# A graph network of four layer kinds: node work of the gated layers moved into the edge loop of VectorE, and a dense conversion shared by three engines

**Trace summary.** The page is one execution under the profiler, slowest core; times in us unless marked ns, Lnnn a source line. Parts: engine busy times, 40 slices in busy tenths (PEclk is TensorE's granted clock), DMA queues, the critical chain, the costliest instruction groups (busy, mean ns, idle before and its releaser), DMA issues. The chain is left out here.

```text
span 3549.3 us, 75248 instructions
## 1 busy us (share of the span) xinstructions
PE 2930.9 (83%) x19033; PEld 2422.0 (68%) x19033; DVE 2191.6 (62%) x4918; ACT 1754.3 (49%) x2930; POOL 2166.1 (61%) x2148
## 2 busy tenths in 40 slices
PE   5888888798886888887799999678888857888884
PEld 3776766344455777886588888568777846777874
DVE  6999987661123555555766666766666666666665
ACT  4777775998862222223244444433433334444443
POOL 5777776001003777775477777367777736777774
PEclk9999999899996999998899999899999978989887
DMA  3444443000004766774799999488888828878782
GB/s 124 124 120 123 121 114 89 1 0 0 9 21 136 218 209 212 216 215 127 226 324 325 326 322 325 142 273 258 267 258 261 263 92 285 260 258 262 257 262 86
DMA packets 432230, 666.67 MB, mean 188 GB/s; under 512 B 70790, under 2 KB 206152, under 8 KB 431897
## 3 DMA queue, kind: packets, MB, share of 16 engines
q1 hardware_dynamic: 338970, 420.29, 35.7%
q0 software_dynamic: 93184, 245.50, 23.7%
HBM read 533.99 MB, written 131.53 MB: 188 GB/s over the span
## 5 line engine op out<-in xcount | busy, mean ns | idle before, releaser
L878 POOL DMA_INDIRECT g_in_rows<-t,g_in_idx x1664 | 1659.5, 997 | 674.3 <-issue 468.6
L1336 ACT ACTIVATE g_in_sig<-g_in_new 128x512 f32<-128x512 f32 x416 | 262.4, 631 | 1192.6 <-DVE g_in_new L1473 1185.8
L1373 PE MATMUL g_in_new<-g_in_dst_rows,g_in_onehot_t 128*128 128x256 f32 x1664 | 545.4, 411 | 92.2 <-ACT g_in_onehot_t L1324 88.0
L1473 DVE TENSOR_TENSOR g_in_new<-g_in_new,g_in_rows 128x512 f32<-128x512 f32 x416 | 286.5, 689 | 377.1 <-DMA g_in_rows<-t,g_in_idx 339.9
L1494 POOL DMA_INDIRECT e_in_rows<-t,all_src x416 | 423.8, 1019 | 128.0 <-issue 125.6
L952 PE MATMUL g_in_sum<-g_in_onehot,g_in_sig 128*128 128x64 f32 x3328 | 448.6, 279 | 0.0
L952 PE MATMUL g_in_sum<-g_in_onehot,g_in_gated 128*128 128x64 f32 x3328 | 428.9, 273 | 4.9 <-DVE gated_in_acc L979 4.9
L1376 PEld LDWEIGHTS g_in_new<-all_mats,g_in_e 128*128 128x128 f32 x2496 | 404.8, 204 | 38.9
L952 PEld LDWEIGHTS g_in_sum<-g_in_onehot,g_in_gated 128*128 128x128 f32 x3328 | 416.9, 197 | 5.3 <-DVE g_in_gated L1477 4.9
L952 PEld LDWEIGHTS g_in_sum<-g_in_onehot,g_in_sig 128*128 128x128 f32 x3328 | 413.9, 196 | 0.0
L1376 PE MATMUL g_in_new<-all_mats,g_in_e 128*128 128x128 f32 x2496 | 404.7, 288 | 0.0
(11 more groups left out here) (241 smaller groups left out, 4536.8 us busy)
## 6 DMA issues: line engine op xcount, KB each, us to landing
g_in_new_in<-new SPq DMA_DIRECT2D x416, 256.0 KB
new<-g_in_new_t SPq DMA_DIRECT2D x312, 256.0 KB
g_in_e_in<-in_attr_t SPq DMA_DIRECT2D x208, 256.0 KB
g_in_e_in<-e SPq DMA_DIRECT2D x208, 256.0 KB
e_in_attr<-in_attr SPq DMA_DIRECT2D x104, 256.0 KB
g_in_rows<-t,g_in_idx POOLq DMA_INDIRECT x1664
g_in_dst_rows<-t_dst SPq DMA_DIRECT2D x832, 32.0 KB
e<-g_in_e SPq DMA_DIRECT2D x104, 256.0 KB
```

The source lines that it names most:

```text
L878: pool.indirect_dma_start(out=rows[:, u, q, :], out_offset=None, in_=table, in_offset=bass.IndirectOffsetOnAxis(ap=idx[:, u * T + q:u * T ...
L1336: act.activation(sig[:, j.two], new[:, j.two], ACT.Sigmoid).then_inc(s_sig, 1)
L1373: pe.matmul(ps_new[j.two][:, 2 * n * P:2 * (n + 1) * P], onehot_t[:, j.two, n * P:(n + 1) * P], dst_rows[:, j.slot, :], start=True, stop=F ...
L1473: dve.tensor_tensor(new[:, j.two], edge_terms, rows[:, u, :, 0:P], ALU.add).then_inc(s_new, 1)
```

**Old kernel.**

| | before |
|---|---|
| median of 3 runs | 3542.74 us (3541.03 to 3549.64) |
| profiled execution, its time / span | 3551.53 / 3549.3 us |
| TensorE matmul busy | 2930.9 us (83%) |
| VectorE (DVE) | 2191.6 us (62%) |
| GpSimd (POOL) | 2166.1 us (61%) |
| ScalarE (ACT) | 1754.3 us (49%) |

**Reference program.**

```python
# mean layer: h = segment_sum(h[src], dst) / max(deg, 1); x = x + relu(h @ W + b)
# sum layer: u = segment_sum(h[src] + e_ij, dst); x = x + layernorm(relu(u @ W1 + b1) @ W2 + b2 + h) * gamma + beta
h = h @ W_emb_h + b_emb_h                      # the gated layers
e = e @ W_emb_e + b_emb_e
for l in range(4):
    h_in, e_in = (h, e)
    Ah, Bh, Dh, Eh = (h @ M[l] + b for each of Aw, Bw, Dw, Ew)
    Ce = e @ Cw[l] + Cb[l]
    e_new = Dh[src] + Eh[dst] + Ce
    sigma = sigmoid(e_new)
    num = segment_sum(sigma * Bh[src], dst)
    den = segment_sum(sigma, dst)
    h_new = _bn(Ah + num / (den + 1e-06), gh[l], bh[l])   # mean and variance over all nodes
    e_new = _bn(e_new, ge[l], be[l])                      # over all edges
    h = h_in + relu(h_new)
    e = e_in + relu(e_new)
return x + h
```

**Change tried.** In the gated layers of the fast path `gates_with_nodes` takes the place of `edges_gates` and `nodes_after_gates`. Edges being sorted, the first nodes of the accumulator are complete while later edges are still on their way: in each round of four groups from the fourth on, VectorE finishes one tile of 128 nodes (add epsilon, reciprocal, times num, plus the own term, statistics), one or two short instructions per group. The own term Ah is made for all nodes at the start of the layer and kept in SBUF. After the edges, 192 columns are left, then the statistics, the update of `h`, the next table (four banks, 16 stage slots) and last the edge statistics, all in the same block. A reciprocal on VectorE replaces ScalarE's Ln and Exp with its correction. The start of the program also tests that tiles are complete in time, else the general path is taken.

In the mean layer GpSimd converts four of 13 pairs of count tiles; in the sum layer GpSimd converts three and VectorE two; the short tasks of the sum layer are spread more finely between the pairs.

The diff, cut to its core (what is left of `gates_with_nodes` is the edge loop of `edges_gates`, unchanged, and `NextTable` is the table of before with 16 slots):

```diff
+LAG = 3
+EARLY = R - LAG
+REST = NP - EARLY * P
...
+            reached = first[:].rearrange("p (r u) -> p r u", u=U)[:, LAG - 1:R - 1, U - 1]
+            then(dve.scalar_tensor_tensor(out=late[:], in0=k.codes[0:1, 0:EARLY], scalar=float(P), in1=reached, op0=ALU.mult, op1=ALU.subtract))
...
+            then(dve.tensor_reduce(misses[:], before[:], AX_X, ALU.max))
+            dve.tensor_tensor(misses[0:1, :], misses[0:1, :], late_any[:], ALU.max).then_inc(s_miss, 1)
...
         n = c * PAIRS + p
+        if p in self.by_scalar:
+            part, of = counts_of(self.k, c, p)
+            wait(act, self.s_used, n - self.SLOTS + 1)
+            act.activation(self.moving[:, n % self.SLOTS, 0:of, 0:size(c)], part, ACT.Copy).then_inc(self.s_by_scalar, 1)
...
+        dve.tensor_copy(self.moving[:, n % self.SLOTS, 0:of, 0:size(c)], part).then_inc(self.s_by_vector, 1)
+    def gpsimd(self, pool, c, p):
+        n = c * PAIRS + p
+        part, of = counts_of(self.k, c, p)
+        wait(pool, self.s_used, n - self.SLOTS + 1)
+        pool.tensor_copy(self.moving[:, n % self.SLOTS, 0:of, 0:size(c)], part).then_inc(self.s_by_pool, 1)
...
+        if p in self.by_vector:
+            pe.wait_ge(self.s_by_vector, c * len(self.by_vector) + self.by_vector.index(p) + 1)
+        elif p in self.by_pool:
+            pe.wait_ge(self.s_by_pool, c * len(self.by_pool) + self.by_pool.index(p) + 1)
+        else:
+            pe.wait_ge(self.s_by_scalar, c * len(self.by_scalar) + self.by_scalar.index(p) + 1)
...
-        dense = Dense(t, k, k.h_in, ps_sum)
+        dense = Dense(t, k, k.h_in, ps_sum, [], [2, 5, 8, 11])
...
+        @block.gpsimd
+        def _(pool):
+            for c in range(NCH):
+                for p in dense.by_pool:
+                    dense.gpsimd(pool, c, p)
...
-        dense = Dense(t, k, k.h_out, ps_sum)
+        dense = Dense(t, k, k.h_out, ps_sum, [3, 7], [2, 6, 10])
...
+            for c in range(NCH + 2):
+                for p in range(PAIRS):
+                    if c < NCH and p in dense.by_pool:
+                        dense.gpsimd(pool, c, p)
+                    if p == 3:
+                        scaled(c - 2)
+                    if p == 7:
+                        lifted(c)
...
-                for q in range(4):
-                    act.wait_ge(s_up, 4 * c + q + 1)
-                    wait(act, s_down, c)
-                    act.activation(hid[:, q, 0:size(c)], ps_hid[q % 2][:, 0:size(c)], ACT.Relu, bias=col(k, COLS["b1"] + q)).then_inc(s_relu, 1)
+                act.wait_ge(s_up, 4 * c + q + 1)
+                wait(act, s_down, c)
+                act.activation(hid[:, q, 0:size(c)], ps_hid[q % 2][:, 0:size(c)], ACT.Relu, bias=col(k, COLS["b1"] + q)).then_inc(s_relu, 1)
...
-                    if p == 2:
-                        up(c - 1)
+                    if 2 <= p < 6:
+                        up(c - 1, p - 2)
...
-                    if p == 8:
+                    if p == 9:
                         down(c - 1)
...
-                dve.wait_ge(s_lifted, NCH)
+                dve.wait_ge(s_lifted, c + 1)
...
-            def staged(c):
-                if not 0 <= c < NCH:
-                    return
-                if len(tiles_of(c)) == TC:
+            def staged(c, i):
...
+                for p in range(PAIRS):
+                    if c < NCH and p in dense.by_vector:
+                        dense.vector(dve, c, p)
...
+                    if 10 <= p:
+                        staged(c - 3, p - 10)
...
+class NodeTiles:
...
+    def columns(self, i):
+        return bass.ds(i * P, P)
+    def products(self, pe, banks):
+        for c in range(NCH):
+            wait(pe, self.s_ah, c - len(banks) + 1)
+            pe.matmul(banks[c % len(banks)][:, 0:size(c)], mat(self.k, LAYER_MATS + 5 * self.layer + 3), chunk(self.k.h, c),
+                      start=True, stop=True).then_inc(self.s_a, 1)
+    def kept(self, act, banks):
+        for c in range(NCH):
+            act.wait_ge(self.s_a, c + 1)
+            act.activation(chunk(self.ah, c), banks[c % len(banks)][:, 0:size(c)], ACT.Identity,
+                           bias=col(self.k, LAYER_COLS + 5 * self.layer)).then_inc(self.s_ah, 1)
+    def add_eps(self, dve, i, at, n, s_acc, added):
+        dve.wait_ge(s_acc, added)
+        wait(dve, self.s_part, i)
+        dve.tensor_scalar(self.near[:, 0:n], self.k.acc[:, 1, at], GATE_EPS, None, ALU.add).then_inc(self.s_near, 1)
+    def invert(self, dve, i, n):
+        dve.wait_ge(self.s_near, i + 1)
+        dve.reciprocal(self.near[:, 0:n], self.near[:, 0:n]).then_inc(self.s_inverse, 1)
+    def multiply(self, dve, i, at, n):
+        dve.wait_ge(self.s_inverse, i + 1)
+        wait(dve, self.s_fresh, i)
+        dve.tensor_tensor(self.part[:, 0:n], self.k.acc[:, 0, at], self.near[:, 0:n], ALU.mult).then_inc(self.s_part, 1)
+    def add_own(self, dve, i, at, n):
+        dve.wait_ge(self.s_part, i + 1)
+        dve.tensor_tensor(self.fresh[:, at], self.part[:, 0:n], self.ah[:, at], ALU.add).then_inc(self.s_fresh, 1)
+    def count(self, dve, i, at):
+        dve.wait_ge(self.s_fresh, i + 1)
+        dve.bn_stats(self.stats[:, bass.ds(i * 6, 6)], self.fresh[:, at]).then_inc(self.s_stats, 1)
+def gates_with_nodes(nc, k, layer):
+    final = layer == LAYERS - 1
+    keeps = layer == 1
...
+            nodes.kept(act, early_banks)
+            relu_of(At(0, 2))
...
+            act.activation(loaded[:], k.ln_eps[:], ACT.Sqrt)
+            act.wait_ge(s_mom, 1)
+            act.activation(std[:, 0:1], moments[:, 0, 1:2], ACT.Sqrt, bias=k.ln_eps[:]).then_inc(s_std, 1)
+            act.wait_ge(s_terms, 1)
+            for c in range(NCH):
+                act.activation(chunk(nodes.ah, c), chunk(nodes.fresh, c), ACT.Relu, bias=shift_node[:], scale=scale_node[:]).then_inc(s_lift, 1)
+            if not final:
+                act.wait_ge(s_mom, 2)
+                act.activation(std[:, 1:2], moments[:, 1, 1:2], ACT.Sqrt, bias=k.ln_eps[:]).then_inc(s_std, 1)
...
+            embed(At(0, 1))
+            turn(At(0, 1))
+            nodes.products(pe, early_banks)
+            pe.wait_ge(nodes.s_ah, NCH)
+            if not final:
+                pe.wait_ge(table.s_bias, 1)
+            edge_terms(At(0, 0))
...
+            if not final:
+                pe.wait_ge(s_newt, G)
+                table.tensor(pe)
...
+            scatter.hot(dve, At(0, 0))
+            scatter.hot(dve, At(0, 1))
+            if not final:
+                table.spread(dve)
+            edge(At(0, 0))
+            edge(At(0, 1))
+            scatter.start(dve)
...
+            def node_work(r, u, i, before):
+                if u == 0 and before:
+                    nodes.add_own(dve, i - 1, nodes.columns(i - 1), P)
+                if u == 1 and before:
+                    nodes.count(dve, i - 1, nodes.columns(i - 1))
+                if u == 1:
+                    nodes.add_eps(dve, i, nodes.columns(i), P, scatter.s_acc, r * U + u - 2)
+                if u == 2:
+                    nodes.invert(dve, i, P)
+                if u == 3:
+                    nodes.multiply(dve, i, nodes.columns(i), P)
...
+            def step_with_nodes(r, u):
+                node_work(r, u, r - LAG, True)
+                step(r, u)
...
+            dve.wait_ge(nodes.s_ah, NCH)
+            for u in range(U):
+                node_work(LAG, u, 0, False)
+                step(LAG, u)
+            with dve.Fori(LAG + 1, R - 1) as r:
+                for u in range(U):
+                    step_with_nodes(r, u)
+            for u in range(U):
+                step_with_nodes(R - 1, u)
+            nodes.add_own(dve, EARLY - 1, nodes.columns(EARLY - 1), P)
+            scatter.add(dve, At(R - 1, U - 2))
+            nodes.count(dve, EARLY - 1, nodes.columns(EARLY - 1))
+            scatter.add(dve, At(R - 1, U - 1))
+            rest = slice(EARLY * P, NP)
+            nodes.add_eps(dve, EARLY, rest, REST, scatter.s_acc, G)
+            nodes.invert(dve, EARLY, REST)
+            nodes.multiply(dve, EARLY, rest, REST)
+            nodes.add_own(dve, EARLY, rest, REST)
+            nodes.count(dve, EARLY, slice(EARLY * P, N))
+            steps = [0]
+            def then(instruction):
+                steps[0] += 1
+                instruction.then_inc(s_dve, 1)
+                dve.wait_ge(s_dve, steps[0])
+            dve.wait_ge(nodes.s_stats, EARLY + 1)
+            dve.bn_aggr(moments[:, 0, :], nodes.stats[:]).then_inc(s_mom, 1)
+            counted(At(R - 1, U - 1))
+            dve.wait_ge(s_std, 1)
+            then(dve.reciprocal(std[:, 0:1], std[:, 0:1]))
+            then(dve.tensor_tensor(scale_node[:], std[:, 0:1], col(k, c0 + 1), ALU.mult))
+            then(dve.tensor_tensor(shift_node[:], moments[:, 0, 0:1], scale_node[:], ALU.mult))
+            dve.tensor_tensor(shift_node[:], col(k, c0 + 2), shift_node[:], ALU.subtract).then_inc(s_terms, 1)
+            for c in range(NCH):
```

(193 more changed lines are left out.)

244 lines of the change are left out of this document (added).

**Effect.** New time over old: 0.9584, so faster.

The kernel takes 3393.38 us (median of 4 runs, 3392.33 to 3403.52) against 3546.19 us before (median of 4 runs, the three of the table above among them): ratio 0.9584, 95% interval 0.957 to 0.9598, faster by 153 us. The forecast was 3425 us, range 3390 to 3475; the measured time lies near its lower end.

The account below looks back on a forecast made before the run. GpSimd's gather descriptors were taken to set the pace in the gated layers, and TensorE's busy time to limit the dense layers. The sum was 3543 - 100 (gated) - 18 (dense) = 3425 us, range 3390 to 3475.

Parts of the forecast that it names:

- Gated layers: Between gated layers: node work moves into gather waits; of 34 us about 7 stay, 27 at each of four layers, 108 in all.
- The rival that VectorE's added passes free the gather slots later: Gated edge loops: five added passes, 1.6 us a round, delay freeing gather slots, cost 147 us, time 3572; slower 0.05.
- The predicted reading: Gated edge loops: VectorE waits about 0.8 us a group, 3.3 a round, for gathered rows, so it absorbs the added passes.
- The start of a layer as even: Start of a gated layer: product added to TensorE, but accumulator clearing goes behind the first one-hots; taken as even.
- The edge statistics: Gaps between gated layers: now after the table, giving back some 3 us three times, so about 100 us gain remain.
- Dense layers: Mean and sum layers: sharing ScalarE's conversion gains at most 10%; TensorE idles some 37 us, half taken: 18 us.
- the unknown of the forecast: Dense layers: how long GpSimd takes for 1,024 strided bytes with three slots; no size given.

**Why the prediction was right, and where its size was off.**

**The main cause.** Two thirds of the gain of 153 us come from node work that hides in the edge loops of the gated layers. With the gated half of the change alone the kernel took 3443.9 us, 102 less than before; with the whole change, but all node work put behind the edges again, it took 3520.6, 127 more than the change. The other 50.5 us come from the two dense layers, which the two traces confirm (17.1 and 34.4 us).

**Gated layers: right, and for the reason given.** The prediction said that between two layers the gathers stand still while VectorE finishes all nodes, that finishing 23 tiles inside the edge loop takes this off the path, and that about 100 us come. With the same operations put behind the edges, in one joined block with the layer's own product made ahead as in the change, the kernel was not only 127 us slower than the change: each of the four ends of a layer was longer by 33 to 34 us, and the loops were as long. In the change the stretch from a layer's last add to the next scaling fell from 34.4 to 5.0 us (7 were expected to stay).

**The rival that VectorE's added passes free the gather slots later: did not come true.** The fear was that these passes, at 1.6 us a round of four groups, fall on the path that frees the buffers for the next gathers, and cost 147 us. The change's instructions on the tile of inverses (duration ns min/median/max) show the first two of five:

```profile
L2549 DVE TENSOR_SCALAR g_in_node_near<-gated_in_acc x96: 209/228/477, 1134.3 to 3373.2; 128x128 f32 x84, 128x128 f32<-128x128 f32 x8, 128x192 f32<-128x192 f32 x4
L2553 DVE RECIPROCAL g_in_node_near<-g_in_node_near x96: 937/946/1354, 1137.7 to 3373.5; 128x128 f32<-128x128 f32 x92, 128x192 f32<-128x192 f32 x4
```

0.23 + 0.95 and three passes of about 0.29 us make 2.0 us a round: the reciprocal alone is over half of what was priced for all five. As records overlap, VectorE is busy 37 us longer in the first edge loop (325 against 288 with the node work behind the edges) and 161 over all four, 1.75 us a round, so 1.6 was nearly right. Yet the four loops together took 2221 us with it and 2220 without. The predicted reading, that VectorE waits long enough for gathered rows, held: from before to after, that wait fell from 340 to 255 us over the kernel, and its wait before the one-hots from 288 to 193.

**The start of a layer as even: nearly.** The four loops grew by 6.2 us together, of which 5.9 in the second layer. The node work is not the reason, since the kernel with all node work behind the edges has 543.5 us there as well (538.1 before, 544.0 after). TensorE is busy through nearly all of that layer, and its busy time grew by 7.6 us (530.3 to 537.9) with the layer's own product, which is now made at the start of the loop. That this product is the cause is argued, not shown by a run.

**The edge statistics: cheaper than thought.** They were priced at 3 us at each of three gaps. From the end of the table to the next layer the time went from 4.5 to 5.0 us: the statistics run while the last table rows are stored.

**Dense layers: the step that failed.** The prediction took TensorE's busy time (137 of 150 us in a piece of the mean layer, 132 of 150 in the sum layer) as what must stay, allowed at most its idle time, 37 us, and forecast half of that, 18. It measured 50.5. The idle time did shrink by about what was forecast, 21 us (mean layer 11.2 to 8.8, sum layer up to its last count matmul 26.1 to 7.8). The other 31 us came out of the busy time itself: 162.9 to 148.2 us in the mean layer, 212.6 to 200.6 in the sum layer, and 29.7 to 25.4 in its drain, for the same matmuls. The traces show two reasons.

First, a share of the recorded busy time was waiting. Here are two windows from the start of one count matmul record of 512 columns to that of the twelfth behind it, in the mean layer, the first before and the last after, and between them a weight load of the first:

```profile
698.77:704.62 5.85, 5.85 (x13) 2.03 (x12) 5.85 (x1) 5.85 (x4) 0.00 (x0) 1.00 0.00 0
...
700.72 0.30 PEld L2017 LDWEIGHTS e_in_sum<-e_in_moving,first_half_in_h_in 128*128 128x128 f32 x2 [0.79 <-ACT e_in_moving L2008]
...
700.92:706.07 5.15, 5.15 (x13) 2.28 (x12) 5.15 (x2) 4.62 (x5) 1.94 (x2) 1.00 0.00 0
```

TensorE is busy for all of both windows, at the full clock, yet the same work takes 5.85 us before and 5.15 after. Four records belong to one conversion. After, nearly all start 0.43 us apart (275 of 289 such steps in the mean layer, against 184 before). Before, each four waited for ScalarE, but no idle time shows: a record lasts 0.59 us, so it still runs on while the next is late, and the first record behind the wait is longer, 0.70 us.

Second, TensorE's clock. In the sum layer before, TensorE stood still for 4.23 us until hidden values came, and the four matmul records behind took 3.78 us where the four ahead took 1.88. The granted clock was 0.50 there, 1.2 in place of 2.4 GHz:

```profile
961.53 1.88 PE L2262 MATMUL e_in_up<-e_in_u,all_mats 128*128 128x512 f32 x4
967.63 3.78 PE L2262 MATMUL e_in_up<-e_in_u,all_mats 128*128 128x512 f32 x4 [4.23 <-ACT e_in_hid L2193]
...
967.60:971.30 3.70, 3.67 (x5) 1.60 (x6) 0.00 (x0) 1.24 (x2) 0.00 (x0) 0.50 0.00 0
```

Four of the six such waits ahead of the drain have a stretch at half clock behind them; in the change the sum layer has none but at its two ends. By the clock records, TensorE was busy at half clock for 24.6 us of the sum layer before and 6.7 after, 10.1 and 3.1 us of the mean layer, 29.7 and 20.6 us of the drain. At half clock these records start 0.85 us apart in place of 0.43, so about half of each difference is time lost. By this estimate the clock makes some 17 of the 31 us, 9 of the 12 in the sum layer and all of the drain's; hidden waiting makes the other 14, 11 of them in the mean layer. Why the clock was higher at the end of the mean layer and in the drain is not shown. With all conversions on ScalarE the mean layer's busy time was 159.7 us at a mean clock of 0.98, against 148.2 at 0.97 in the change, which bears this out. So busy time was no floor: it held both waiting and matmuls at half clock. The Trainium skill says on its page "Perfetto Trace Analysis", section "Identifying the Most-Contended Engine", that matmul busy share is no good measure of how near a kernel is to the roofline, what the engine could do at its peak; the two windows above agree, with the same full busy share and 5.85 against 5.15 us.

**GpSimd's conversion, the unknown of the forecast, is no slower than ScalarE's.** The change's instructions on the converted tile (duration ns min/median/max) have a median of 2.05 us on GpSimd and 2.06 on ScalarE for pairs of 1,024 columns mostly:

```profile
L2024 ACT ACTIVATE e_in_moving<-counts_in_counts x119: 308/2060/2092, 650.1 to 1005.5; 128x1024 f32<-128x1024 uint8 x90, 128x128 f32<-128x128 uint8 x15, 128x512 f32<-128x512 uint8 x12, 128x64 f32<-128x64 uint8 x2
L2036 POOL CAST e_in_moving<-counts_in_counts x49: 403/2047/2077, 650.1 to 1003.7; 128x1024 f32<-128x1024 uint8 x42, 128x128 f32<-128x128 uint8 x7
```

With all conversions back on ScalarE the kernel took 3415.3 us, 22 more. With only the sum layer's finer spread undone it took 3395.6, which can't be told from the change. In the sum layer the two steps shorten one queue and overlap: 287 us before, 258 with sharing alone, 265 with the spread alone, 252 with both. In the mean layer only sharing counts: 172 to 157.

**What to carry to other kernels.**

Where a loop waits for something it can't hurry, here gathers, work on finished parts of its result is free in it, as long as the loop's slack is larger than the work; compare the length of the loop with and without it, not the busy time. Don't take the busy time of TensorE for the floor of a stage when another engine feeds it piece by piece: part of that busy time can be waiting, and part can be matmuls at half clock behind a longer wait. Look at how far apart the matmuls start, and at the clock. Two remedies for one queue are not to be added up.

**What the runs showed that was not expected.**

In the last layer GpSimd adds x and h as soon as its gathers are issued, and VectorE's next gating, a product of two SBUF tiles that takes 0.69 us elsewhere, took 8.19 us. The timeline of the change:

```profile
3355.75 0.69 DVE L2873 TENSOR_TENSOR g_in_new<-g_in_new,g_in_rows 128x512 f32<-128x512 f32 x1 [3.09 <-DMA g_in_rows<-t,g_in_idx]
...
3357.14 8.19 DVE L2877 TENSOR_TENSOR g_in_gated<-g_in_sig,g_in_rows 128x512 f32<-128x512 f32 x1 [0.69 <-ACT g_in_sig L2700]
3357.44 8.07 POOL L2623 TENSOR_TENSOR all_x_and_h<-all_x_and_h 128x512 f32<-128x512 f32 x7
```

It ended within 0.2 us of the last of GpSimd's seven adds. All five kernels with this last layer have one such gating, of 3.6 to 8.3 us; before, none of the 416 took over 0.77. With the node work behind the edges the adds began 4 us ahead of the gating, which took 3.85 us and again ended with them. The Trainium skill, page "SBUF — State Buffer", section "Who interferes with whom", says that a VectorE instruction with two SBUF inputs contends with a GpSimd instruction that reads SBUF, that the lock is exclusive, and that the order of issue decides which one blocks. The traces agree that VectorE's product is held while GpSimd adds; but in the change VectorE's record begins first, and it is held through all seven adds (the starts of GpSimd's records are rough). What this costs the end of the kernel, at most the 7.5 us by which the gating was longer, was not tried.

The reciprocal on VectorE takes far more per column than a product of two tiles: 3.35 us for 512 columns against 0.69.
